# Axial attention with group norm: attend and sums placed between the turned maxima and the shift

## The diff under test

- TensorE: `attend` and then `sum_probs` of the pair before stand between `transpose_max` and `shift`; the order of the two is swapped. Behind the shift stand the q, k products of the next-but-one step (first pair) or V of the next step (second pair). V of a step is thus projected at the end of the step before; the gates stay in their step.
- VectorE: the three parts of gating a pair are one block, `gate`, behind `combine_max`, instead of being spread around the search for maxima. The second residual of a step moves into the next.
- ScalarE: V copies stand first in a step, q and k copies and casts are regrouped. GpSimd and the stores follow.
- Start: q and k of step 1 are projected partly ahead of the first shift and into other banks; the first layer norm is one two-operation instruction per row; GpSimd makes the lower part of xt of step 1.
- End: the same order holds in the last step, so gating of pair 2 x STEPS - 2 is done in the step and only the last pair's stands behind it.

```diff
--- before.py
+++ after.py
...
@@ -293,13 +295,12 @@
             def step(it, b):
                 if from_step(it, STRIP_STEPS - 1) and has_next(it):
                     copy_stacks(it + 1, 1 - b)
-                if from_step(it, 2):
-                    store(2 * it - 3, 1)
                 if from_step(it, 1):
                     store(2 * it - 2, 0)
+                    store(2 * it - 1, 1)
 
             steps_of(sp, step)
...
             def step(it, b):
                 if is_int(it) and it == 0:
                     return first_step()
                 second = has_second(it)
 
-                if has_next(it):
-                    upper_part(it + 1, 1 - b, 1, 1)
+                if is_int(it) and it == 1:
+                    second_step_front()
+                else:
+                    for half in range(2):
+                        take_v(it, b, half)
+                    if has_next(it):
+                        upper_part(it + 1, 1 - b, 1, 1)
+                    if second:
+                        take_xt(it + 2)
+                    for g in range(HG):
+                        take_gates(it, b, g)
+                    if second:
+                        xt_upper(it + 2, b)
+                    for half in range(2):
+                        softmax_exp(2 * it, 0, half)
+
                 if second:
-                    take_xt(it + 2)
-                for half in range(2):
-                    take_v(it, b, half)
-                take_gates(it, b, 0)
-                if not second:
-                    take_gates(it, b, 1)
-                for half in range(2):
-                    softmax_exp(2 * it, 0, half)
-
-                if second:
-                    xt_upper(it + 2, b)
-                    take_gates(it, b, 1)
-                    take_qk(it + 2, 0, 0)
-                    take_qk(it + 2, 0, 1)
-                    upper_part(it + 2, b, 0, 0)
-                    upper_part(it + 2, b, 0, 1)
-                    take_qk(it + 2, 1, 0)
+                    for j in range(2):
+                        take_qk(it + 2, 0, j)
+                    if is_int(it) and it == 1:
+                        act.wait_ge(raw_score_ps, 8)
+                    for j in range(2):
+                        upper_part(it + 2, b, 0, j)
+                    for j in range(2):
+                        take_qk(it + 2, 1, j)
                     upper_part(it + 2, b, 1, 0)
                 for half in range(2):
                     softmax_exp(2 * it + 1, 1, half)
-                if second:
-                    take_qk(it + 2, 1, 1)
 
             steps_of(act, step)
...
@@ -731,6 +751,11 @@
                 dve.wait_ge(attn_gated, pair + 1)
                 nc.vector.tensor_tensor(og[:, pb], gated[:], inv_sb[:], ALU.mult).then_inc(og_sb, 1)
 
+            def gate(it, b, half, pb):
+                gate_attention(it, b, half)
+                invert(2 * it + half)
+                divide_by_sums(2 * it + half, pb)
+
...
                 dve.wait_ge(gn_mm, 4)
                 nc.vector.tensor_tensor(xg[:, it % 2], xg[:, it % 2], gn_of_channels(1, gn), ALU.add).then_inc(
                     first_xg, 1)
 
             dve.wait_ge(gn_mm, 3)
-            first_group_norm(0, gn_row_ps)
+            first_group_scale(0, gn_row_ps)
+            first_group_offset(0, gn_row_ps)
             ln_stats_of(0, 0)
             dve.wait_ge(ln_bn, 1)
             ln_combine(0, 0)
             ln_variance(0, 0)
+            powers_of_two()
             dve.wait_ge(ln_mv_ready, 1)
-            nc.vector.tensor_tensor(xn[:, 0], xg[:, 0], over_channels(ln_mv[:, 0, :, 0]), ALU.subtract).then_inc(
-                first_norm, 1)
-            powers_of_two()
             dve.wait_ge(ln_pool, 1)
-            dve.wait_ge(first_norm, 1)
-            nc.vector.tensor_tensor(xn[:, 0], xn[:, 0], over_channels(ln_rstd[:, 0]), ALU.mult).then_inc(first_norm, 1)
...
             def step(it, b):
                 if is_int(it) and it == 0:
                     return first_step()
-                invert(2 * it - 2)
                 for n in range(2):
                     find_max(2 * it, n)
-                if from_step(it, 2):
-                    add_residual(it - 2, 1, 1)
+                add_residual(it - 1, 0, 0)
+                if has_second(it) and from_step(it, 2):
+                    cut_xt(it + 2)
                 if has_third(it):
                     dve.wait_ge(ln_bn, 2 * it + 7)
-                gate_attention(it - 1, 1 - b, 0)
+                combine_max(2 * it)
                 if has_third(it):
                     ln_combine(it + 3, 1 - b)
                     ln_variance(it + 3, 1 - b)
-                combine_max(2 * it)
-                divide_by_sums(2 * it - 2, 0)
-                if has_second(it):
-                    cut_xt(it + 2)
-
-                invert(2 * it - 1)
+                gate(it - 1, 1 - b, 1, 1)
+                if is_int(it) and it == 1:
+                    cut_xt(3)
+
                 for n in range(2):
                     find_max(2 * it + 1, n)
-                add_residual(it - 1, 0, 0)
-                gate_attention(it - 1, 1 - b, 1)
+                add_residual(it - 1, 1, 1)
                 combine_max(2 * it + 1)
-                divide_by_sums(2 * it - 1, 1)
                 if has_fourth(it):
                     ln_stats_of(it + 4, b)
+                gate(it, b, 0, 0)
 
             steps_of(dve, step)
             last, lb = STEPS - 1, (STEPS - 1) % 2
-            invert(2 * last)
-            gate_attention(last, lb, 0)
-            divide_by_sums(2 * last, 0)
             invert(2 * last + 1, last_sums)
-            add_residual(last - 1, 1, 1)
             gate_attention(last, lb, 1, last_attn)
             divide_by_sums(2 * last + 1, 1, last_attn)
...
@@ -979,8 +996,8 @@
 
             def transpose_max(pair):
                 pe.wait_ge(max_sb, 2 * pair + 2)
-                if from_step(pair, 3):
-                    pe.wait_ge(y_rdy, pair - 2)
+                if from_step(pair, 2):
+                    pe.wait_ge(y_rdy, pair - 1)
                 nc.tensor.matmul(turned_max, row_max[:].rearrange("p r k -> p (r k)"), turn_ident[:],
                                  start=True, stop=True).then_inc(max_ps, 1)
 
@@ -1001,6 +1018,8 @@
                 pe.wait_ge(probs_sb, 2 * pair + 2)
                 if not is_int(pair) or pair >= 1:
                     pe.wait_ge(sums_turned, pair)
+                if to is sums:
+                    pe.wait_ge(negmax_sb, pair + 2)
                 for k in range(HEAD_ROWS):
                     for r in range(QUADS):
                         q = slice(r * DIM_HEAD, (r + 1) * DIM_HEAD)
@@ -1027,7 +1046,7 @@
             def project_out(pair, pb, bank=out_bank):
                 pe.wait_ge(og_sb, pair + 1)
                 if bank is out_bank:
-                    pe.wait_ge(sums_turned, pair + 2)
+                    pe.wait_ge(sums_turned, pair + 1)
                 for s in range(PAIR):
                     for g in range(HG):
                         done = nc.tensor.matmul(bank[:, s * C:(s + 1) * C], og[:, pb, g, s * P:(s + 1) * P],
...
@@ -1064,84 +1081,118 @@
             pe.wait_ge(w_hi_rdy, 2)
             pe.wait_ge(w_lo_rdy, 2)
             for g in range(HG):
-                project_qk(0, 0, g)
-            pe.wait_ge(first_lo, 1)
+                first_project_qk(g)
+            pe.wait_ge(raw_stats, STEPS)
+            pe.wait_ge(qk_hi, 4)
+            pe.wait_ge(first_lo, 4)
+            raw_scores_of(0, 0, 0, 0)
             transpose_x(1, 1)
-            raw_scores(0, 0, 0)
+            raw_scores_of(0, 0, 0, 1)
             project_v(0, 0, work_a)
             pe.wait_ge(xt_sb, 2)
             project_v(0, 1, work_b)
+            qk_bank = strip_qk_banks[1]
+            pe.wait_ge(xt_hi_rdy, 2)
+            upper_heads(0, 0, 1, qk_bank[0])
             transpose_max(0)
+            pe.wait_ge(v_rdy, 1)
+            upper_heads(1, 0, 1, qk_bank[1])
             pe.wait_ge(consts_ready, 2)
             shift(0)
 
             def first_step():
+                wait_xt_lower(1)
+                for j in range(2):
+                    lower_heads(j, 0, 1, qk_bank[j]).then_inc(qk_ps, 1)
                 pe.wait_ge(v_rdy, 2)
-                for g in range(HG):
-                    project_qk(1, 1, g)
+                for j in range(2):
+                    heads_of(j, 1, 1, qk_bank[2 + j]).then_inc(qk_ps, 1)
                 raw_scores(0, 0, 1)
                 for g in range(HG):
-                    pe.wait_ge(first_lo, 5 + g)
+                    pe.wait_ge(first_lo, 7)
                     project_gates(0, g, (work_b, work_a)[g])
+                pe.wait_ge(gate_sb, 2)
+                transpose_x(2, 0)
                 pe.wait_ge(first_lo, 8)
                 transpose_max(1)
-                pe.wait_ge(gate_sb, 2)
-                transpose_x(2, 0)
+                attend(0, 0, 0, 0)
+                sum_probs(0, 0, 0)
```

(171 more changed lines are left out.)

31 lines of the change are left out of this document (13 added, 18 removed).

## The program it belongs to

```python
xn = layer_norm(group_norm(x)) * ln_g + ln_b          # (64, 128, 128)
q, k, v = xn @ Wq * 32**-0.5, *split(xn @ Wkv, 2)     # 256 wide each
attn = softmax(einsum('bhid,bhjd->bhij', q, k))       # 64 x 8 heads of 128 x 128
out = einsum('bhij,bhjd->bhid', attn, v)
out = (out * sigmoid(xn @ Wg + bg)) @ Wo + bo
return x + out
```

## Baseline

| | value |
|---|---|
| time, median of 3 | 312.68 us (311.84 to 312.69) |
| time of the profiled execution | 312.05 us |
| its span | 310.2 us |
| TensorE busy | 274.2 us, 88% (weight loads 221.9 us) |
| VectorE busy | 247.4 us, 80% |
| ScalarE busy | 195.2 us, 63% |
| GpSimd busy | 196.4 us, 63% |
| mean granted TensorE clock | 0.986 |
| one step in the middle (151.0 to 166.9 us) | TensorE 15.41, VectorE 13.92, ScalarE 12.19, GpSimd 12.64 us busy |

### One profiled run, no edit

The page is one execution under the profiler, slowest core; times in us unless marked ns, Lnnn a source line. Parts: engine busy times, 40 slices in busy tenths (PEclk is TensorE's granted clock), DMA queues, the critical chain, the costliest instruction groups (busy, mean ns, idle before and its releaser), DMA issues.

```text
span 310.2 us, 10734 instructions
## 1 busy us (share of the span) xinstructions
PE 274.2 (88%) x4194; PEld 221.9 (72%) x4194; DVE 247.4 (80%) x542; ACT 195.2 (63%) x288; POOL 196.4 (63%) x179
## 2 busy tenths in 40 slices
PE   2688568899999999999999999999999999995975
PEld 2566456587777787777777777878787878784864
DVE  1497878498898989898988888888888776776775
ACT  0101456786777777777786868687878787862520
POOL 8103467899878787878878796969696754440000
PEclk9997999999999999999999999999999999999978
DMA  5970000037575748383838383838484757666001
GB/s 157 299 178 2 1 0 2 2 80 175 125 167 133 181 115 203 90 203 92 203 90 203 89 203 91 202 94 200 105 188 116 170 137 165 146 150 159 19 19 53
DMA packets 34601, 38.84 MB, mean 125 GB/s; under 512 B 4880, under 2 KB 21904, under 8 KB 34576
## 3 DMA queue, kind: packets, MB, share of 16 engines
q1 hardware_dynamic: 33168, 37.77, 51.2%
q10 hardware_dynamic: 1408, 0.72, 0.8%
HBM read 4.92 MB, written 4.19 MB: 29 GB/s over the span
## 4 chain that ended last, share of the span: by engine, by line
PE 26%; POOL 18%; DVE 16%; ACT 14%; issue 13%; SPq 6%; DMA 5%; POOLq 0%; ACTq 0%; DVEq 0%
ACT probs L483 9%; SPq L273 6%; PE work_a L909 5%; PE sum_ps L1033 5%; POOL qk_part L385 5%; POOL ln_rstd L364 4%; PE score_ps L975 4%; DVE xt_cut L581 4%; POOL xn L375 4%; POOL xn L372 4%; DMA x_sb<-in_x 3%; ACT xt L441 3%; DVE og L732 2%; DMA stack<-qk_part 2%; PE sum_ps L1007 2%
## 5 line engine op out<-in xcount | busy, mean ns | idle before, releaser
L385 POOL TENSOR_TENSOR qk_part<-qk,qk_part 128x512 f16<-128x512 f32 x56 | 64.0, 1167 | 37.9 <-ACT qk_part L458 37.9
L694 DVE TRANSPOSE_TENSOR_REDUCE row_max<-score_ps 128x32 bf16<-128x1024 f32 x64 | 76.2, 1228 | 5.6 <-PE score_ps L965 2.2
L483 ACT ACTIVATE probs<-score_ps,exp_scale 128x1024 f32<-128x1024 f32 x64 | 67.7, 1109 | 14.5 <-PE score_ps L993 14.5
L975 PE MATMUL score_ps<-stack 128*128 128x128 f16 x448 | 32.4, 220 | 5.0 <-ACT probs L483 3.1
L975 PEld LDWEIGHTS score_ps<-stack 128*128 128x128 f16 x448 | 25.1, 98 | 13.3 <-ACT probs L483 8.0
L1007 PE MATMUL sum_ps<-probs,sum_cols 128*32 128x128 f32 x992 | 34.4, 280 | 0.0
L458 ACT CAST qk_part<-qk 128x512 f16<-128x512 f32 x56 | 33.3, 620 | 0.9
L1022 PE MATMUL attn_ps<-probs,v_sb 128*32 128x128 f32 x992 | 33.5, 277 | 0.0
L1033 PE MATMUL sum_ps<-wo_sb,og 128*128 128x128 f32 x240 | 33.4, 282 | 0.0
L712 DVE STREAM_TRANSPOSE sum_t<-sum_ps 128x128 f32<-128x128 f32 x31 | 9.8, 316 | 25.3 <-PE sum_ps L1007 25.3
L1033 PEld LDWEIGHTS sum_ps<-wo_sb,og 128*128 128x128 f32 x240 | 29.1, 192 | 0.3 <-DVE og L732 0.2
(11 more groups left out here) (156 smaller groups left out, 620.5 us busy)
## 6 DMA issues: line engine op xcount, KB each, us to landing
stack<-qk_part SPq DMA_DIRECT2D x224, 128.0 KB, 2.4
out<-y_sb SPq DMA_DIRECT2D x32, 128.0 KB, 1.9
x_sb<-in_x SPq DMA_DIRECT2D x7, 512.0 KB, 8.3
x_sb<-in_x SPq DMA_DIRECT2D x2, 256.0 KB, 5.9
w_sb<-in_L_conv_Wkv ACTq DMA_DIRECT2D x1, 256.0 KB, 7.4
w_sb<-in_L_conv_Wq ACTq DMA_DIRECT2D x1, 128.0 KB, 6.6
w_sb<-in_L_conv_Wg ACTq DMA_DIRECT2D x1, 128.0 KB, 7.1
wo_sb<-in_L_conv_Wo ACTq DMA_DIRECT2D x1, 128.0 KB, 7.0
```

The costliest lines, as they stand in the source:

```text
L385: nc.gpsimd.tensor_tensor(qk_part[:, b, 2 * j + 1, g], qk[:, g, j], qk_part[:, b, 2 * j, g], ALU.subtract).then_inc(qk_lo, 1)
L483: nc.scalar.activation(probs[:, pb, HALVES[half]], score_ps[:, HALVES[half]], ACT.Exp, scale=exp_scale[:, 1:2]).then_inc(probs_sb, 1)
L694: nc.vector.tensor_reduce(row_max[:, quads, 0:SUM_BLOCKS], score_ps[:, quads].rearrange("p r k (c t) -> p r (k c) t", c=SUB), AX.X, ALU.ma ...
L975: done = nc.tensor.matmul(score_ps[:, r, k], stack[:, b, r, 1, g, tok], stack[:, b, r, 0, g, tok], start=k == 0, stop=False, skip_group_ch ...
```

## Expected

TensorE was taken to bound the repeated step. 9.8 us from the steps plus 1.4 at the end less 1.0 for new waits made 10.2 us, so 312.7 would become 302.5 us, 80% between 295.5 and 310.0.

## On the chip

The edit cost 7.7% of the run time.

| | before | after |
|---|---|---|
| time, median | 312.69 us (311.84 to 315.89, 4 runs) | 336.57 us (335.51 to 339.48, 4 runs) |
| ratio to before | | 1.077 (1.071 to 1.083) |
| span of the profiled execution | 310.2 us | 334.0 us |

The change makes the kernel 7.7% slower.

A forecast was written before the change was run, and what follows sets the result against it.

The forecast's parts named there:

- new small waits: Waits the new order might open, place not named: 1 us lost in all.
- the other order at the start: Start of the kernel: the changed order there was taken to gain or cost nothing.
- 0.7 us back in each of 14 steps: Repeated step of 15.9 us on TensorE: 0.7 of 1.8 us of stops regained, 14 x 0.7 = 9.8 us.
- 1.8 us of stops of TensorE's weight loads per step: Repeated step before: loads stop 0.6 us for exponentials, 0.5 for maxima, 0.4 for copied xt, 0.3 for V.
- the waits for the exponentials go: TensorE behind the shift: q, k or V products fill the 0.6 us wait for ScalarE's exponentials, which mostly goes.
- The cap by the stack copies: Sync queue: 15 copies taking 9.66 us leave a step of about 15.1 us, so at most 0.8 us gain per step.
- The rival named, VectorE's longer chain: Gating whole ahead of the next maxima makes VectorE's chain 16.5 us per step, 321 us in all; slower given 0.08.
- The end: Last but one pair's sums and attend, 1.87 and 1.61 us, move ahead of the last shift: 1.4 us back.

## Review

### Why the prediction was wrong

**The main cause.** The kernel works in 16 steps. In each, TensorE makes q and k products that read xt, the normed and turned input; VectorE cuts xt, and GpSimd makes its lower part from the cut. The changed order of TensorE puts the first of these products ahead of the second raw scores and so needs the lower part 3.2 us earlier in the step (7.6 us after the step's first raw scores, 167.45 - 159.86, against 10.8 us before, 169.22 - 158.40). GpSimd still made it behind the group norm of a later step, ready 8.7 us after those scores (8.8 us before). TensorE waited 1.1 us for it in every step, and the step went from 15.9 to 17.1 us. With that one instruction moved ahead of the group norm, the kernel went from 336.6 to 318.5 us and the step to 15.88 us. The same edit in the kernel before gave a ratio of 0.999, so it is the two orders together that cost. In the changed kernel, moving it took 11.8 us out of the 12 steps from 2 to 14 and 5.3 us out of step 1, most of the latter by the clock, as told below.

**The steps that failed.** The prediction expected 10.2 us less and got 23.9 us more. Three terms of its sum are wrong. It took "new small waits" at 1 us in all: the wait for the lower part of xt cost 1.1 us in every step, and the 12 steps from 2 to 14 took 12.7 us more. It took the other order at the start at nothing: step 1 took 12.1 us more. And it gave 0.7 us back in each of 14 steps, 9.8 us: that gain did not come either, with the new wait or without it.

**Step 1 was forecast at nothing and cost 12.1 us.** That is the other half. From its first raw scores to those of step 2, TensorE's products were busy 24.79 us after and 16.29 us before. 4.8 us of the difference is the lower clock in that execution: the same 359 products took 20.00 us where the clock stayed up. The other 3.7 us are work brought in from neighbouring steps (359 products against 333: the second q and k group and V of step 2, and one more output projection); the part ahead of step 1 got no shorter for it (62.08 us against 62.00). The rest is waiting: 4.3 us (29.10 - 24.79) against 0.8 us (17.05 - 16.29). In step 1 the products ask for xt, its upper part and its lower part one after the other, behind an exponential of 2.1 us on ScalarE.

What tips the clock is open. It fell at 77.4 us, at the end of waits of 0.8, 1.6, 1.4 and 0.5 us, and stayed up where only the last of them was gone. But with the q and k products of step 1 put back behind the raw scores, only the waits of 0.8 and 1.6 us were left, and the clock fell all the same (0.93 in the stretch); with GpSimd's edit besides, behind the same two waits, it stayed at 1.00. Each is one profile. Nor is it shown that the 4.8 us are in every execution of the changed kernel: the profiled one has a mean granted clock of 0.968 and a span of 334.0 us, another one of 0.980 and 333.8 us. The Trainium skill (TensorE: Matmul & The Clock Gate, part 1 on the clock gate) says that the throttled level is the resting state and activity releases it. By that rule, the trace agrees in so far as each fall in step 1 came behind idle stretches of TensorE; the same stretches did not always bring one.

**The gain that did not come.** The prediction read 1.8 us of stops of TensorE's weight loads per step and expected most of those for the exponentials and for V to go. Not all of the 1.8 us are idle time of the array, since weight loads also stop while earlier products still run. The starts of the products show what is. Before the turn of the maxima and before the product that needs xt, in the kernel before:

```profile
153.76 0.39 PE L909 MATMUL work_a<-xt_hi,w_lo 128*128 128x512 f32 x1
153.99 0.40 PE L909 MATMUL work_a<-xt_lo,w_hi 128*128 128x512 f32 x1
154.48 0.22 PE L984 MATMUL sum_ps<-turn_ident,row_max 128*128 128x128 bf16 x1
```

```profile
145.66 0.28 PE L909 MATMUL work_b<-w_lo,xt_hi 128*128 128x256 f32 x1
145.77 0.28 PE L909 MATMUL work_b<-w_hi,xt_lo 128*128 128x256 f32 x1
146.21 0.38 PE L909 MATMUL work_a<-w_hi,xt_hi 128*128 128x256 f32 x1 [0.17 <-ACT xt L441]
```

Products of 512 columns start 0.23 us apart and those of 256 columns 0.12 us. So the load that waited 0.5 us for the maxima held the products up by 0.26 us (154.48 - 153.99 - 0.23), and that for xt by 0.32 us (146.21 - 145.77 - 0.12). The load that waited 0.3 us for V held up nothing: the products around it start at 147.62 and 147.86. For the exponentials 0.40 us are left of 0.6: the eight score products from 158.41 take 0.45 us, and the next eight start at 159.26. That makes about 1.0 us a step, an estimate from these starts. It is more than the products' own waits of 0.4 us show, as the modelled end of a product lies behind the usual start of the next: a step in which products are busy 15.44 of 15.93 us has more room than 0.5 us.

The changed order did not use that room. With the lower part of xt in time the stop for the maxima is gone, but weight loads wait 0.9 us in a step for the exponentials, three times 0.3, where they waited 0.6 us before, and 0.6 us for xt instead of 0.4. The step is 15.88 us against 15.93, and the 12 steps took 191.82 us against 190.89. So the step of the prediction that failed here is that the waits for the exponentials go: they grew by about as much as the stop for the maxima had held the products up. The Trainium skill (Perfetto Trace Analysis, on identifying the most-contended engine) judges TensorE's headroom by its share of peak arithmetic and the busy share of weight loads, not by busy products. The second share is 78% here (12.50 of 15.93 us); by it the headroom would be 3.4 us a step, an estimate. No order tried here used it: the repeated step was never below 15.88 us, though single steps of 15.52 us stand behind longer ones.

**What held of the move.** Attend and sums do fill TensorE's wait for the negated maxima: with the shift put ahead of them again, the lower part of xt in time and the q and k products of step 1 put back, the step rose from 15.88 to 16.99 us and the kernel from 320.2 to 335.5 us. The kernel before already filled that gap with gate or q and k products, so exchanging the fillers brought nothing. It did oblige the displaced products to fill the next gap, behind the shift: with q and k put back behind the raw scores in all steps, TensorE waited 1.2 and 0.4 us for the exponentials and the kernel took 338.8 us. From there they reach for xt too early.

**The cap by the stack copies** (a step of 15.1 us at the least) was never reached. In the changed kernel the copies ran from 162.16 to 172.48, 4.5 us ahead of the scores at 177.0. They were waited for once in a while: 1.58 and 1.19 us in the kernel with the lower part of xt in time and step 1's q and k products put back.

**The rival named, VectorE's longer chain** (321 us), had the right sign and the wrong cause: in the changed step VectorE is busy 14.11 of 17.14 us and waits for TensorE's raw scores, 2.0 us a step. With the lower part of xt in time and VectorE's order as changed, the step is 15.88 us.

**The end** was forecast at 1.4 us less; from the first raw scores of step 14 it took 1.1 us less. Sums and attend of the last but one pair, 1.87 and 1.61 us behind the last shift, now take 0.88 and 1.01 us ahead of it. But the term was read from rows at the lower clock: the granted clock was 0.50 from 298.0 to 301.4 us in the kernel before, and 1.00 over the two in the changed one. So most of what they lost in length is the clock, and that 1.1 comes near 1.4 is in part luck.

**What stays open.** The kernel with both repairs (the lower part of xt in time, and step 1's q and k products put back) still has a span 8.2 us over that of the kernel before: 5.4 us in step 1, 2.1 us ahead of it, 2.5 us in steps 2 to 14, and 1.8 us less at the end. The 2.1 us ahead of step 1 came with a granted clock of 0.88 from 30 to 62 us, against 1.00, and need not come from the program: the changed kernel, with the same program there, reached step 1 at 62.08 us and not at 64.07, and the kernel before with GpSimd's edit alone at 65.08 us in its profile against 62.00. No run was made that mends step 1 fully: its wait for xt behind the exponential was 1.6 us in every run but the one with the shift ahead of attend and sums (0.9 us), and moving the copy of xt ahead of the exponential on ScalarE is untested. So is an order with only one of attend and sums ahead of the shift.

### What to carry to other kernels

When products move forward on one engine, look up for each of their operands when it is made, on which in-order queue, and behind what: here the operand's maker kept its place, and a lead of 2 us turned into a wait of 1.1 us. Take what a stop costs TensorE from the starts of its products: stops of the weight loads made 1.8 us of it in a step, the starts about 1.0 us. And a wait that is filled at one place can open at another: here the exponentials, which the forecast took for nearly settled, took the room again. A first step written out by hand has other waits than the loop and needs its own row in the sum.

### What was not expected of the hardware

- The lower clock behind a few short waits: in the profiled execution, 3.5 us more waiting in step 1 came with a further 4.8 us of the same products at a lower granted clock (mean 0.82 against 1.00 in that stretch). Behind the same two waits of 0.8 and 1.6 us the clock fell in one kernel (0.93) and not in another (1.00).
- Two edits that both take waits and lower clock out of the same step do not add up: 336.6 us became 318.5 with one, 330.7 with the other and 320.2 with both.
